# Node order inside a block of a graph kernel: partition-major instead of tile-major

### What is the reference?

```python
def l0(x, adj, W, b):
    deg = jnp.clip(jnp.sum(adj, axis=1, keepdims=True) + 1.0, 1.0, None)
    h = (adj @ x + x) / deg
    out = relu(jnp.concatenate([x, h], axis=1) @ W + b)
    return out / jnp.maximum(jnp.linalg.norm(out, axis=1, keepdims=True), 1e-12)

def l1(x, adj, W):
    for k in range(2):
        x = tanh(jnp.concatenate([adj @ x, x], axis=1) @ W[k])
    return x

x = layernorm(x + l0(x, adj, L0_gnn_W, L0_gnn_b))
x = layernorm(x + l1(x, adj, L1_gnn_W))
```

### What does the change do?

Node 8p+t of a block now lies on partition p of tile t. Each partition then gets eight neighbouring rows of x, one piece of 2 KB instead of eight of 256 bytes, and stores its results in the same way. The rows of the adjacency are dealt out alike: a piece still takes two rows of 4 KB for each partition, which are now neighbours instead of 128 rows apart. Columns of the adjacency stay in order in `marks`, so the packing picks the columns of a tile with a step of eight bytes in its weight load. Besides, on ScalarE's queue the first layer's own weights and bias are requested before the second x block, SyncE's queue requests the first x block, and ScalarE counts the first piece before it copies the first turned x block.

```diff
-    adj_t = adj.rearrange("(j q p) (i c) -> j i p q c", q=TB, p=P, c=BLK)
-    out_t = out.rearrange("(j t p) d -> j p t d", t=TB, p=P)
+    adj_t = adj.rearrange("(j p q) (i c) -> j i p q c", q=TB, p=P, c=BLK)
+    out_t = out.rearrange("(j p t) d -> j p t d", t=TB, p=P)
...
-            eng.dma_start(tiles(zpart[:, I, :]), x[I * BLK:(I + 1) * BLK, :].rearrange("(t p) d -> p t d", p=P)
+            eng.dma_start(tiles(zpart[:, I, :]), x[I * BLK:(I + 1) * BLK, :].rearrange("(p t) d -> p t d", p=P)
...
+                        if J == 0 and k == 0 and u == 0:
+                            load_x(sp, 0)
                         if J == 0 and u == 1 and k < NB - 2:
                             load_x(sp, k + 2)
...
-            load_x(act, 0)
-            load_x(act, 1)
             act.wait_ge(zeroed, 1)
             for dst, src_ap in [... own weights and bias ...]:
                 act.dma_start(dst, src_ap).then_inc(own_weights_landed, 16)
+            load_x(act, 1)
...
-            save_x_turn(0)
             for J in range(NB):
                 for k in range(NB):
                     piece = 4 * (J * NB + k)
                     count(piece)
+                    if J == 0 and k == 0:
+                        save_x_turn(0)
...
+                columns = marks[:, h].rearrange("p q (c a) -> p q a c", a=TB)
                 for a in range(TB):
                     at = (h * TB + a) * NV
                     for q in range(QH):
-                        mm = pe.matmul(ps_pack[:, at:at + NV], marks[:, h, q, a * P:(a + 1) * P],
+                        mm = pe.matmul(ps_pack[:, at:at + NV], columns[:, q, a, :],
                                        pow2[:, q, :], start=q == 0, stop=q == QH - 1)
```

### Where does the old version spend its time?

One profiled execution on the slowest core, in us unless ns is written; L12 is line 12 of the kernel. 1 busy time (PEld: TensorE's weight loads), 2 busy tenths in 40 slices (PEclk: granted clock), 3 DMA queues, 4 the chain that ended last, 5 costly groups with the idle time before them and its releaser, 6 DMA issues. The chain is left out here.

```text
span 1047.8 us, 27254 instructions
## 1 busy us (share of the span) xinstructions
PE 924.7 (88%) x11186; PEld 669.7 (64%) x11186; DVE 795.2 (76%) x2094; ACT 570.4 (54%) x620; POOL 120.8 (12%) x136
## 2 busy tenths in 40 slices
PE   3877757777998888998999999999999999999996
PEld 3767757576776765877777776774666544444443
DVE  3878787888798889799889769877455566666664
ACT  3977777777887887887888876820222100000000
POOL 2000023005006004003002100002000000000001
PEclk9998788888999999999999999999999999999998
DMA  9999999999999999999999999900000000000000
GB/s 335 387 389 409 407 408 408 408 408 408 402 401 407 407 397 409 405 393 408 408 394 407 407 364 386 408 23 1 1 1 2 1 11 10 11 11 11 12 1 22
DMA packets 87596, 274.66 MB, mean 262 GB/s; under 512 B 21936, under 2 KB 21936, under 8 KB 87472
## 3 DMA queue, kind: packets, MB, share of 16 engines
q1 hardware_dynamic: 84928, 272.27, 66.5%
q10 hardware_dynamic: 2544, 0.62, 0.3%
HBM read 270.78 MB, written 2.10 MB: 260 GB/s over the span
## 5 line engine op out<-in xcount | busy, mean ns | idle before, releaser
L413 ACT ACTIVATE signs<-raw 128x2048 uint8<-128x2048 uint32 x256 | 488.9, 1910 | 132.3 <-DMA raw<-in_adj 130.2
L905 DVE TENSOR_SCALAR marks<-raw 128x2048 uint8<-128x2048 f32 x256 | 306.5, 1231 | 47.8 <-DMA raw<-in_adj 39.2
L655 PE MATMUL accx<-parts,planes 128*128 128x129 f16 x4096 | 273.9, 227 | 55.3 <-DVE planes L928 52.1
L655 PEld LDWEIGHTS accx<-parts,planes 128*128 128x128 fp8e4 x4096 | 258.6, 101 | 69.3 <-issue 61.1
L1111 DVE TENSOR_SCALAR ring<-packed 128x256 uint32<-128x256 uint32 (+1 forms) x736 | 147.5, 274 | 43.5 <-PE accx L783 28.8
L602 PE MATMUL ps_pack<-pow,marks 128*128 128x32 bf16 x4096 | 123.4, 177 | 33.8 <-DVE marks L905 31.4
L602 PEld LDWEIGHTS ps_pack<-pow,marks 128*128 128x128 fp8e4 x4096 | 116.2, 96 | 41.6 <-issue 41.2
L928 DVE TENSOR_SCALAR planes<-packed 128x256 uint32<-128x256 uint32 x512 | 115.8, 299 | 8.5 <-DVE packed L912 0.5
L679 PE MATMUL accy<-planes,y_pair 128*128 128x512 fp8e4 x448 | 102.7, 383 | 0.0
L783 PE MATMUL accx<-ring,x_pair 128*128 128x512 fp8e4 x448 | 100.0, 379 | 0.0
L783 PE MATMUL accy<-ring,x_pair 128*128 128x512 fp8e4 x384 | 85.0, 379 | 0.0
(11 more groups left out here) (125 smaller groups left out, 728.9 us busy)
## 6 DMA issues: line engine op xcount, KB each, us to landing
raw<-in_adj SPq DMA_DIRECT2D x256, 1024.0 KB, 11.9
out<-result SPq DMA_DIRECT2D x7, 256.0 KB, 2.6
zpart<-in_x SPq DMA_DIRECT2D x6, 256.0 KB, 12.2
zpart<-in_x ACTq DMA_DIRECT2D x2, 256.0 KB, 11.4
out<-result SPq DMA_DIRECT2D x2, 128.0 KB, 1.9
w_own<-in_L_gnn_W ACTq DMA_DIRECT2D x4, 16.0 KB, 9.8
w_own<-in_L_gnn_W SPq DMA_DIRECT2D x4, 16.0 KB, 9.1
bias<-in_L_gnn_b ACTq DMA_DIRECT2D x1, 32.0 KB, 11.1
```

The costliest lines, as they stand in the source:

```text
L413: act.activation(signs[:, piece % 2, :], raw[:, piece % SLOTS, :].bitcast(U32), ACT.Sign, accum_out=nonzero[:, piece:piece + 1]).then_inc( ...
L655: mm = pe.matmul(row_products(tile), planes[:, at, a, q * P:(q + 1) * P], parts[:, I * TB + a, 0:PARTS], start=k == 0 and a == 0 and tile ...
L905: dve.tensor_scalar(out_ap.bitcast(U8), raw[:, piece % SLOTS, :], 1.0, 64.0, ALU.is_equal, ALU.mult).then_inc(marked, 1)
```

### How fast was the old version?

| | before |
|---|---|
| median of three runs | 1050.41 us |
| profiled execution | 1049.56 us |
| its span | 1047.8 us |
| PE busy | 924.7 us (88%) |
| PE weight loads busy | 669.7 us (64%) |
| VectorE busy | 795.2 us (76%) |
| ScalarE busy | 570.4 us (54%) |
| bytes moved | 274.66 MB |

### What happened to the run time?

New time over old: 1.008, so slower.

The changed kernel takes 1058.66 us, the kernel before 1050.19 us in the same six rounds (1050.41 us in its first three). The ratio is 1.008, with a 95% interval of 1.007 to 1.009: slower by 8.5 us, clear of noise. One of the six executions of the kernel before took 1837.33 us, far outside the rest, and the ratio leaves it out; without it the median before is 1049.97 us and the difference 8.7 us.

What follows compares the result with a forecast made beforehand. Transfers were taken to set the pace while the adjacency is read, with TensorE limiting too from about 600 us. Gains of about 4.5 and 0.5 us, the step free, gave 1050.4 - 5 = 1045.5 us, range 1040 to 1080 us.

Steps and rivals of the forecast that it cites:

- the eight-byte step in the weight loads: In packing, 32 load-and-product pairs take 0.95 us, one pair 25 ns; the step was taken as free, the likeliest case.
- The rival: Packing's strided weights load one column at a time, 32 ns more a pair; ends near 1088 us; slower by over 2%: 0.25.
- Where the price falls: During the adjacency reading, transfers set the pace until late; from about 600 us TensorE, busy 78.7 of 80 us, limits too.
- The gain from larger packets: In the first row of blocks, x without 256-byte pieces lifts 388 to 408 GB/s: 92 to 87.5 us, about 4.5 us.
- the last store: At the kernel's end, result stores in 2 KB pieces shorten only this store, by perhaps 0.5 us.
- The earlier start: Own weights asked for first start TensorE's work on x some us earlier; counted as nothing, transfers at their limit by 13 us.
- The order of adjacency rows: In the adjacency reading, pieces stay at 4 KB and their rate was expected to stay.

### Why was the prediction wrong?

The forecast was 1045.5 us, 5 us faster; the changed kernel took 1058.66 us, 8.5 us slower. That is inside the stated range of 1040 to 1080 us and within 2%, but on the other side: the kernel became slower, not faster.

**The cause.** The weight loads of packing, which turn the byte marks of the adjacency into bits, read every eighth byte in the changed kernel, and that makes packing slower. With the step alone in the kernel before, the time rises by 11.1 us to 1061.48 us; with the step alone undone in the changed kernel it falls by 11.5 us to 1047.17 us. 32 pairs of load and product take 1.21 us instead of 0.95, whichever way the rest of the kernel is arranged. For 64 blocks of 64 pairs each that makes 33 us, and 11 us of it reach the end.

**The step that failed: the eight-byte step in the weight loads was taken as free.** The prediction put this term at nothing, as the likeliest case, without a measurement behind it. Taking off the last product (0.18 us), a pair takes 33.2 ns instead of 24.8 (1.21 - 0.18 and 0.95 - 0.18, over 31), so the term was 8.4 ns a pair and about 11 us at the end, twice the gain forecast. The profile before could not show this, as all its weight loads of packing read neighbouring bytes. What it did show is that the 32 columns don't set the pace of packing (a 129-column product goes at 57 ns, 0.44 ns a column, so by this estimate 32 columns are 14 of the 24.8 ns), which left the load as a candidate, and that TensorE was full late in the reading. With those two facts, an unmeasured change to the load was the largest open term and should not have been entered as zero. The Trainium skill ("SBUF — State Buffer", section on the DMA port swizzle) says that SBUF is read in lines of 16 bytes and that at least two accesses to a line are needed for full bandwidth. By that rule a step of four or eight bytes is free and sixteen is not. Measured, four is free (0.95 us for 32) and sixteen costs 1.11 us more, as the rule has it; eight costs 0.26 us, against it. The same passage puts the distance that is free at 16 for int8, which the 2.06 us for 32 pairs at sixteen bytes doesn't bear out. For this weight load of one-byte elements the measurements decide.

**The rival named the right cost, but its size and its path were off.** It supposed that a strided load would take one column at a time, at the pace of the 129-column products, 57 ns a pair, so 32 ns more. It had the late blocks pay for it, the last 16 in full (32 us) and the 16 before them in part (10 us). At eight bytes the price is 8.4 ns, a quarter. Scaled by it, 42 us becomes 11 us, which is also what the runs show, but that agreement is partly luck. With the step alone, the first 32 blocks, which were to pay nothing, lose 3.6 us, the next 16 lose 1.6 us (2.6 by the scaled sum) and the last 16 lose 6.6 us (8.4 by the scaled sum). A step of sixteen bytes is where the supposed pace appears: (2.06 - 0.21) / 31 = 60 ns a pair. The rival's sum puts such a pace at 1088 us, and the kernel took 1160.07 us: at that price the early blocks don't hide it any more. From 105 to 210 us the adjacency comes at 334 GB/s instead of 408, and TensorE's granted clock is 0.70 instead of 0.85; what the longer packing does by itself and what the lower clock adds wasn't told apart.

**Where the price falls: right in kind, but it begins earlier.** The prediction said that transfers set the pace early and that TensorE limits too from about 600 us. With the step alone in the kernel before, VectorE's saves of the packed bits of a block are on time at the 21st of 64 blocks (235 us), 8.5 us late at the 56th (611 us) and 11.8 us late at the 64th (704 us), so most of the loss had come by about the time named. The early blocks hide the price of 0.52 us a block in TensorE's waits (it is busy 73.0 of 105 us from 105 to 210 us in the kernel before), and the later 43 keep about half of it. Only from the 53rd block on does nearly all of it count (5.0 of 5.7 us in 11 blocks).

**The gain from larger packets: right in kind, a little large.** Foreseen were 4.5 us from x in 2 KB pieces instead of 256 bytes, as the rate in the whole first row of blocks would rise from 388 to 408 GB/s, and 0.5 us from the last store. Measured, the pieces of x and of the results together bring 3.7 us (1050.61 to 1046.92 us, two kernels that differ in nothing else), and all that is in the change but the step brings 3.2 us (1050.42 to 1047.17 us). The 388 GB/s didn't hold for the whole row: from 52 to 105 us the kernel before already moved 399 GB/s. Counted by these windows, 39 us at 388 and 53 us at 399 brought to 408, about 3 us were to be had, an estimate close to what came. The rate from 26 to 52 us rose to 403 GB/s and not quite 408. From the request of the last store to the end of the span it is 3.7 us instead of 3.8, so that store brought about 0.1 us. The Trainium skill ("DMA: Bandwidth & Descriptors", Specifications) puts the smallest transfer for full rate at 512 bytes; the traces are in line with it, with 389 GB/s from 26 to 52 us while x comes in pieces of 256 bytes and 404 while it comes in pieces of 2 KB, all else equal. No size in between was run.

**The earlier start: right.** Nothing was counted for asking for the first layer's own weights before the second block of x, as the transfers were already at their limit. TensorE did begin its first product with these weights at 12.2 us instead of 19.4, but with the new order of the first requests alone the kernel took 1050.61 us against 1050.42.

**The order of adjacency rows: right.** The adjacency was expected to keep its rate. With the changed kernel's weight loads put back to neighbouring bytes, the new order took 1047.17 us and the old one 1046.92. The lower rate in the late windows after (396 instead of 403 GB/s from 420 to 600 us) looks like slower memory, but it appears with the step alone too (395 GB/s in the old order of rows), and with plain packing it is gone in either order of the rows (402 GB/s in the new, 405 in the old). It is TensorE holding up the reading.

### What carries over to other kernels?

Before rearranging data so that a transfer gets longer pieces, look where the inverse permutation ends up. Here it moved from the transfers of x and of the results, 2 MB each and together worth 3.7 us, into 4096 weight loads on the engine that is full when the reading ends, at 8.4 ns each. A step in a weight load of one-byte elements wasn't free or dear as such: four bytes cost nothing, eight a little, sixteen more than doubled the pair, so measure the step you mean to use. The lower transfer rate next to a fuller TensorE was a symptom here; putting the one suspected operation into the old kernel told it from a cause in one run. The 1047 us with plain packing are no gain that can be taken as they stand: with neighbouring bytes loaded, the packed bits are in another order than x, and a kernel that computes the two layers would have to restore it somewhere.

A price for each operation can't be scaled to the end of the kernel by one fixed share of it. Of 33 us of extra packing 11 us reached the end, a third; with the step of sixteen bytes it was 113 of about 142 us (1160.07 against 1047.17 us), most of it.

### What did the runs show of the hardware that was not expected?

- A weight load of 128 x 128 fp8 elements with its 32-column product, in a run of 32 pairs, takes 24.8 ns at a step of one or four bytes, 33.2 ns at eight and 60 ns at sixteen, at a granted clock of 1.00. The load records by themselves have medians of 95, 97, 118 and 171 ns at steps of one, four, eight and sixteen bytes; they overlap the products.
- Dealing rows of the adjacency out 8 neighbours to a partition instead of 128 rows apart, each still giving 4 KB, changes nothing (1047.17 against 1046.92 us).
- Of 33 us of extra work on the busiest engine, 11 us reached the end, though the profile gives that engine 88% of the span before: two and a half of eight rows of blocks hid all of it, and the rest about half.
